# Attention scores of a whole image on eight TensorE tiles in four PSUM banks, and the projection bias added in the MLP

**Profile.** The page is one execution under the profiler, slowest core; times in us unless marked ns, Lnnn a source line. Parts: engine busy times, 40 slices in busy tenths (PEclk is TensorE's granted clock), DMA queues, the critical chain, the costliest instruction groups (busy, mean ns, idle before and its releaser), DMA issues.

```text
span 504.1 us, 21443 instructions
## 1 busy us (share of the span) xinstructions
PE 461.7 (92%) x9630; PEld 351.5 (70%) x9630; DVE 380.6 (75%) x549; ACT 294.8 (58%) x437; POOL 379.5 (75%) x376
## 2 busy tenths in 40 slices
PE   0766999999999999999999999996999999999995
PEld 0534877877877887887887877785566766667664
DVE  2765897898898888889889889793477667776652
ACT  1234567647656556566566665534666777667761
POOL 2658989979979979979979888840588888888830
PEclk9997999999999999999999999999899999999999
DMA  8201442411411411511110110100002311320333
GB/s 164 63 1 33 118 98 53 107 25 41 110 25 34 117 25 29 123 25 28 40 25 23 44 25 24 44 4 3 1 19 71 85 42 46 85 72 18 85 90 81
DMA packets 9986, 27.04 MB, mean 54 GB/s; under 512 B 3368, under 2 KB 3368, under 8 KB 7976
## 3 DMA queue, kind: packets, MB, share of 16 engines
q1 hardware_dynamic: 9896, 25.68, 21.4%
HBM read 9.15 MB, written 8.39 MB: 35 GB/s over the span
## 4 chain that ended last, share of the span: by engine, by line
PE 80%; ACT 9%; DMA 4%; DVE 3%; SPq 1%; issue 1%; ACTq 0%; DVEq 0%
PE work L686 27%; PE outs L686 18%; PE scores L686 13%; PE trans L686 8%; PE trans L782 6%; ACT kT L603 4%; PE scores L822 4%; PE work L701 3%; ACT qT L605 3%; DMA params<-in_params 2%; DMA kX<-kT 2%; PE outs L810 1%; SPq L277 1%; ACT probsT L638 1%; SPq L269 1%
## 5 line engine op out<-in xcount | busy, mean ns | idle before, releaser
L367 POOL TENSOR_TENSOR probs<-probs,negmax 128x1024 f32<-128x1024 f32 x64 | 124.4, 1945 | 27.0 <-DVE negmax L482 27.0
L333 POOL TENSOR_TENSOR stat_rstd<-stat_var,minus_half 128x8 f32<-128x8 f32 (+1 forms) x62 | 104.9, 1691 | 5.0
L476 DVE TENSOR_TENSOR probs<-scores,bias 128x1024 f32<-128x1024 f32 x64 | 78.1, 1220 | 27.3 <-PE scores L686 27.2
L638 ACT ACTIVATE probsT<-trans 128x1024 f32<-128x1024 f32 x64 | 65.5, 1023 | 27.0 <-PE trans L782 27.0
L338 POOL TENSOR_TENSOR xn<-x,stat_mean 128x256 f32<-128x256 f32 (+1 forms) x91 | 77.2, 866 | 4.1
L482 DVE TENSOR_REDUCE negmax<-probs 128x16 f32<-128x1024 f32 x64 | 78.1, 1220 | 2.2
L686 PEld LDWEIGHTS work<-params,probs 128*64 128x64 f32 x2048 | 62.2, 138 | 23.5 <-DVE x L570 20.5
L686 PE MATMUL scores<-kX,qT 32*64 32x128 f32 x2048 | 71.4, 276 | 7.4 <-DVE probs L476 4.6
L686 PEld LDWEIGHTS outs<-vX,probsT 128*64 128x64 f32 x2048 | 65.3, 138 | 13.7 <-issue 9.4
L782 PEld LDWEIGHTS trans<-ident,probs 128*128 128x128 f32 x512 | 56.2, 142 | 26.0 <-issue 13.0
L686 PE MATMUL outs<-vX,probsT 128*64 128x34 f32 x2048 | 72.1, 225 | 2.4 <-ACT probsT L638 1.4
(11 more groups left out here) (63 smaller groups left out, 656.2 us busy)
## 6 DMA issues: line engine op xcount, KB each, us to landing
kX<-kT SPq DMA_DIRECT2D x124, 64.0 KB, 2.0
x<-in_x SPq DMA_DIRECT2D x32, 224.0 KB
out<-x SPq DMA_DIRECT2D x28, 224.0 KB
x<-in_x SPq DMA_DIRECT2D x32, 32.0 KB
out<-x SPq DMA_DIRECT2D x28, 32.0 KB
out<-x SPq DMA_DIRECT2D x16, 56.0 KB
params<-in_params SPq DMA_DIRECT2D x1, 741.5 KB, 11.7
out<-x SPq DMA_DIRECT2D x16, 8.0 KB
```

The source lines that it names most:

```text
L333: nc.gpsimd.tensor_tensor(stat_rstd[:, cols], stat_var[:, cols], minus_half[:, cols], ALU.pow).then_inc(ln_rstd, pieces)
L367: nc.gpsimd.tensor_tensor(e, e, top, ALU.add).then_inc(shifted, 1)
L476: nc.vector.tensor_tensor(e[:, :].rearrange("q (u a m) -> q a u m", u=2, a=2), scores[:, :].rearrange("q (a u m) -> q a u m", a=2, u=2), b ...
L638: nc.scalar.activation(probsT[n % 2][:, :], trans[:, :], ACT.Exp)\
```

**Starting point.**

| what | us |
|---|---|
| median of 3 runs | 505.39 (505.28 to 506.8) |
| profiled execution, its own time | 505.93 |
| its span | 504.1 |
| TensorE matmul (PE) busy | 461.7 (92%) |
| TensorE weight load (PEld) busy | 351.5 (70%) |
| VectorE (DVE) busy | 380.6 (75%) |
| GpSimd (POOL) busy | 379.5 (75%) |
| ScalarE (ACT) busy | 294.8 (58%) |
| share of PE on the chain that ended last | 80% |

**Task.**

```python
h = _ln(x, ln1_g, ln1_b)
h = jnp.roll(h, (-s, -s), axis=(1, 2))
win = _window_partition(h, w)                      # (32*16, 64, 64)
qkv = win @ qkv_w + qkv_b
...
attn = jnp.einsum('bnhd,bmhd->bhnm', q, k) * hd ** (-0.5)
attn = attn + bias.transpose(2, 0, 1)[None]
attn = attn.reshape(B, nW, nh, N, N) + mask[None, :, None]
attn = jax.nn.softmax(attn.reshape(nB, nh, N, N), axis=-1)
out = jnp.einsum('bhnm,bmhd->bnhd', attn, v).reshape(nB, N, C)
out = out @ proj_w + proj_b
...
x = x + out
h2 = _ln(x, ln2_g, ln2_b)
h2 = jax.nn.gelu(h2 @ fc1_w + fc1_b) @ fc2_w + fc2_b
return x + h2
```

**Change tried.** The scores of both pairs of an image are issued together, in odd steps, into four banks; pair k of the image takes the halves of the partitions in the order w ^ k, so that eight tiles are addressed in turn. The first two of these banks are also where the probabilities are transposed, which gives both sides new waits. The mask gets 128 more columns, for the turned halves of odd pairs. In even steps the fills go behind the transposes. The second half of the projection Y of a group is issued two steps later. The projection bias is added piece by piece, five pieces late in the attention phase and 27 in the MLP.

```diff
     if not first:
-        tasks += [(4.5, "Y", 0), (6.5, "Y", 1)]
+        tasks += [(6.5, "Y", 0)]
...
+        if g >= 2:
+            found.append((STEPS * g + 0.5, "Y", g - 2, 1))
...
+Y_BIAS_STEPS = [PAIRS - 2 * STEPS + i for i in range(4)] + [PAIRS - 2]
...
-                 ("bf2", C), ("rpb", HEADS * N), ("mask", 2 * P), ("proj", C), ("w1", 2 * P),
+                 ("bf2", C), ("rpb", HEADS * N), ("mask", 3 * P), ("proj", C), ("w1", 2 * P),
...
-        scores = psum("scores", 2)
-        trans = psum("trans", 2)
+        scores2 = psum("scores", 4)
+        scores = [scores2[:, 0:2 * BANK], scores2[:, 2 * BANK:4 * BANK]]
+        trans = scores[0]
...
             def bias_and_max(n):
                 k = n % 2
                 e = probs[n % 4]
-                dve.wait_ge(scores_ready, n + 1)
+                b = bias[:, 1:3, :] if k else bias[:, 0:1, :].to_broadcast([P, 2, BANK])
+                dve.wait_ge(scores_ready, n // 2 + 1)
...
             def sum2(s):
                 dve.wait_ge(ln_mean, MEANS + max(s - 3, 0))
+                dve.wait_ge(y_biased, s + 1)
                 row_sum(x[:, s * PIECE:(s + 1) * PIECE], s % PIECES)
-            def add_y_bias(g, half):
-                dve.wait_ge(ln_centred, PIECES * (g + 1))
-                dst = x[:, g * ROW + half * 2 * PIECE:][:, 0:2 * PIECE].rearrange("q (a f) -> q a f", f=C)
-                nc.vector.tensor_tensor(dst, dst, y_bias[:, :].unsqueeze(1).to_broadcast([P, 2 * WIN, C]),
+            def add_y_bias(s):
+                dve.wait_ge(y_added, COUNT["Y", s // PIECES, 1])
+                dst = x[:, s * PIECE:(s + 1) * PIECE].rearrange("q (a f) -> q a f", f=C)
+                nc.vector.tensor_tensor(dst, dst, y_bias[:, :].unsqueeze(1).to_broadcast([P, WIN, C]),
                                         ALU.add).then_inc(y_biased, 1)
...
-                if n < PAIRS and n % STEPS in (3, 5):
-                    add_y_bias(n // STEPS, (n % STEPS - 3) // 2)
+                if n in Y_BIAS_STEPS:
+                    add_y_bias(Y_BIAS_STEPS.index(n))
...
                 if s + 4 < S:
                     sum2(s + 4)
+                if s + 5 < S:
+                    add_y_bias(s + 5)
...
                 squares_of(n)
-                for kind, of, i in tasks_at(n):
-                    take(kind, of, i)
+                if n % 2:
+                    for kind, of, i in tasks_at(n):
+                        take(kind, of, i)
                 if 0 <= n - TR < PAIRS:
                     exp(n - TR)
                 if 0 <= n - OUT < PAIRS:
                     copy_oT(n - OUT)
+                if n % 2 == 0:
+                    for kind, of, i in tasks_at(n):
+                        take(kind, of, i)
...
-            def score(n):
-                image, k = divmod(n, 2)
+            def score(image):
                 two = image % 2
...
-                if n:
-                    pe.wait_ge(scores_taken, n)
+                if image:
+                    pe.wait_ge(scores_taken, 2 * image)
+                if image > 1:
+                    pe.wait_ge(probsT_ready, 2 * image - 2)
                 for u in range(2):
                     for p in range(2):
-                        at = (2 * k + u) * P + p * N
-                        for w in range(2):
-                            for hh in range(2):
-                                rows = slice(32 * (2 * w + hh), 32 * (2 * w + hh + 1))
-                                out = scores[w * N:(w + 1) * N, hh * BANK + u * 256:][:, 0:256]\
-                                    .rearrange("q (h p m) -> q p h m", h=2, p=2)[:, p]
-                                done = mm(out, qT[two][rows, at:at + N], kX[two][rows, :, at:at + N])
+                        for k in range(2):
+                            at = (2 * k + u) * P + p * N
+                            for w in range(2):
+                                half = w ^ k
+                                for hh in range(2):
+                                    rows = slice(32 * (2 * w + hh), 32 * (2 * w + hh + 1))
+                                    out = scores[k][half * N:(half + 1) * N, hh * BANK + u * 256:][:, 0:256]\
+                                        .rearrange("q (h p m) -> q p h m", h=2, p=2)[:, p]
+                                    done = mm(out, qT[two][rows, at:at + N], kX[two][rows, :, at:at + N])
                 done.then_inc(scores_ready, 1)
-            def transpose_probs(n):
+            def transpose_probs(n, image):
                 pe.wait_ge(shifted, n + 1)
+                pe.wait_ge(scores_taken, 2 * image + 1)
...
             for n in range(PAIRS + TAIL):
-                if n + 1 < PAIRS:
-                    score(n + 1)
+                if n % 2 and n + 1 < PAIRS:
+                    score((n + 1) // 2)
                 if 0 <= n - PV < PAIRS:
                     weigh(n - PV)
-                for kind, of, i in tasks_at(n):
-                    fill(kind, of, i)
+                if n % 2:
+                    for kind, of, i in tasks_at(n):
+                        fill(kind, of, i)
                 if 0 <= n - TR < PAIRS:
-                    transpose_probs(n - TR)
+                    transpose_probs(n - TR, min((n + 1) // 2, PAIRS // 2 - 1))
                 if 0 <= n - OUT < PAIRS:
                     transpose_o(n - OUT)
+                if n % 2 == 0:
+                    for kind, of, i in tasks_at(n):
+                        fill(kind, of, i)
```

More of the change, by code:

```diff
@@ L58, in shift_masks @@
             out[wj % 2, :, v, wj // 2, :] = np.where(differ, NEG, 0.0)
-    return out.reshape(P, 2 * P)
+    straight = out.reshape(P, 2 * P)
+    turned = np.concatenate([straight[N:], straight[:N]])
+    return np.concatenate([straight[:, :P], turned], 1)
 TR, PV, OUT = 1, 2, 3
@@ L87, in all_tasks @@
             found.append((STEPS * g + s, kind, of, i % GI))
+    found.append((PAIRS + 0.5, "Y", GROUPS - 2, 1))
     return found + [(PAIRS + OUT + 0.5, "Y", GROUPS - 1, w) for w in range(2)]
@@ L192, in build @@
         hidden = [[probs[2 * i + half] for half in range(2)] for i in range(2)]
-        xT2_bank = [scores[:, 0:BANK], scores[:, BANK:2 * BANK]]
+        xT2_bank = [scores[1][:, 0:BANK], scores[1][:, BANK:2 * BANK]]
         fc1_bank = [trans, outs2]
@@ L461, in _ @@
                     .to_broadcast([P, HEADS, 2, N])
-                m = mask[:, j * P:(j + 1) * P].rearrange("q (p m) -> q p m", p=2).unsqueeze(1)\
-                    .to_broadcast([P, HEADS, 2, N])
                 for at in ((0, 1), (2,))[j]:
+                    m = mask[:, at * P:(at + 1) * P].rearrange("q (p m) -> q p m", p=2).unsqueeze(1)\
+                        .to_broadcast([P, HEADS, 2, N])
                     nc.vector.tensor_tensor(
@@ L473, in bias_and_max @@
                 e = probs[n % 4]
-                dve.wait_ge(scores_ready, n + 1)
+                b = bias[:, 1:3, :] if k else bias[:, 0:1, :].to_broadcast([P, 2, BANK])
+                dve.wait_ge(scores_ready, n // 2 + 1)
                 nc.vector.tensor_tensor(
                     e[:, :].rearrange("q (u a m) -> q a u m", u=2, a=2),
-                    scores[:, :].rearrange("q (a u m) -> q a u m", a=2, u=2),
-                    bias[:, k:k + 2, :].rearrange("q u (a m) -> q a u m", a=2), ALU.add)\
+                    scores[k].rearrange("q (a u m) -> q a u m", a=2, u=2),
+                    b.rearrange("q u (a m) -> q a u m", a=2), ALU.add)\
                   .then_inc(scores_taken, 1)
@@ L521, in add_y @@
                 dve.wait_ge(work_ready["Y"], COUNT["Y", of, w])
-                dve.wait_ge(y_biased, 2 * (of + 1))
                 rows = x[:, of * ROW:(of + 1) * ROW]
@@ L619, in _ @@
             act.wait_ge(biases_summed, 1)
-            nc.scalar.activation(bqkv[:, 1:2], scores[:, 1:2], ACT.Copy).then_inc(params_ready, 1)
-            nc.scalar.activation(v_bias[:, :], scores[:, 2:3].to_broadcast([P, P]), ACT.Copy)\
+            nc.scalar.activation(bqkv[:, 1:2], scores2[:, 1:2], ACT.Copy).then_inc(params_ready, 1)
+            nc.scalar.activation(v_bias[:, :], scores2[:, 2:3].to_broadcast([P, P]), ACT.Copy)\
               .then_inc(params_ready, 1)
-            nc.scalar.activation(bqkv[:, 0:1], scores[:, 0:1], ACT.Copy, scale=float(HD) ** -0.5)\
+            nc.scalar.activation(bqkv[:, 0:1], scores2[:, 0:1], ACT.Copy, scale=float(HD) ** -0.5)\
               .then_inc(params_ready, 1)
-            nc.scalar.activation(bf1[:, :], scores[:, 3:5], ACT.Copy).then_inc(params_ready, 1)
+            nc.scalar.activation(bf1[:, :], scores2[:, 3:5], ACT.Copy).then_inc(params_ready, 1)
             act.wait_ge(zeroed, 2)
@@ L637, in exp @@
                 act.wait_ge(trans_ready, n + 1)
-                nc.scalar.activation(probsT[n % 2][:, :], trans[:, :], ACT.Exp)\
+                nc.scalar.activation(probsT[n % 2][:, :], trans, ACT.Exp)\
                   .then_inc(probsT_ready, 1)
@@ L739, in _ @@
             for t in range(3):
```

(24 more changed lines are left out.)

**Forecast.** TensorE was taken to bound both phases. 505.4 us - 29 (shorter scores) + 13 (wait for the exponential) + 1 (GpSimd) + 1 (VectorE) + 1 (parameter load) = 492.4 us; 8 times in 10 between 480 and 505.

**Outcome.** About level: a run takes 0.45% less time than it did.

| what | before | after |
|---|---|---|
| median of 20 runs, us | 506.76 (505.28 to 508.89) | 505.10 (500.75 to 512.09) |
| ratio after to before, 95% interval | | 0.9955 (0.9933 to 0.9977) |
| profiled execution: span, us | 504.1 | 505.7 |
| its mean granted clock | 0.989 | 0.975 |

The change makes the kernel faster by 0.45%, about 2.3 us (0.0045 x 506.8; the medians lie 1.7 us apart), where 13 us were forecast. The ratio leaves out two runs of after, at 510.31 and 512.09 us, which lie more than 1.5% above its fastest. The profiled execution of after took 507.5 us, 2.4 us above its median, so its losses are a little larger than the typical ones.

The account below looks back on a forecast made before the run.

Parts of the forecast that it names:

- 3 us of other costs: Three allowances of 1 us each: work left to GpSimd, VectorE's bias adds in the MLP, and the larger parameter load at the start.
- Eight tiles overlap, down to 18 ns per instruction: In the scores: if eight tiles overlap as four do, an image's 64 instructions take about 1.16 us instead of 2.06.
- All of the saving on the chain that sets the time: TensorE's shorter scores remove 0.9 us per image, 29 us over 32 images, all of it on the chain.
- The wait of the product for its exponential: In even steps about 0.9 us of work remains to cover a 1.02 us exponential; 0.4 us per image, 13 us in all.
- Nothing for any other wait or for the clock: The sum's only costs were 13 us for the exponential and 1 us each for GpSimd, VectorE and the parameter load.
- VectorE and TensorE taking turns, the way to slower: Transposes and scores wait for bias adds; at 1.3 us per image instead of 0.4, about 521 us; slower had chance 0.14.
- The projection bias added in the MLP: VectorE gains 27 half-size adds in the MLP, about 17 us, mostly fitting beside TensorE; 1 us allowed.

**Why the prediction was right in direction and wrong in size.**

The change was forecast to gain 13 us, from 505.4 to 492 us, as 29 us less TensorE work against 13 us of waits for the exponential and 3 us of other costs. It gained 2.3 us: 505.1 us, ratio 0.9955 (0.9933 to 0.9977), outside the range of 480 to 505 by 0.1 us.

**The main cause.** The saving came, and TensorE lost it again in waits and at a lower clock, most of it in places for which the sum had nothing. In the profiles the scores took 31.5 us less. Idle time of TensorE grew by 22.5 us, of which 7.8 us stand ahead of the product that was forecast to wait and 14.7 us elsewhere, and the other matmuls took 6.0 us longer. In 14 of 28 images the period was 9.0 us where 9.50 us was the mean before, 0.5 us less, where 13 us over 32 images had been 0.4 us each. The other 14 took 12.7 us more in all, nine of them at a wait for keys.

What the waits are worth was measured in part. In even steps only the output transposes and the V fill stand between the probability transposes and the product that needs their exponential; with that exponential halved the ratio went from 0.9955 to 0.9796 (8.1 us). With the waits for the spread keys taken out it was 0.9892 (3.2 us, with a wide interval, 0.9831 to 0.9952). With the QK fill issued ahead of the product, which shortens the loop of scores, product, QK fill, copies and key transfers, it was 0.9808 (7.4 us). That swap also removes 5.4 us of waits ahead of V, of which 4.2 us were there before, so it is not a measure of the key loop alone. The swap and the halved exponential together gave 0.9659 (15.0 us), nearly the sum of the two.

**Eight tiles overlap, down to 18 ns per instruction: right.** An image's scores were forecast at 1.16 us where they took 2.06; the timeline has 1.13 us from the first score to the first product behind it (205.65 to 206.78), 0.93 us less, or 30 us over 32 images by estimate, where 29 were forecast. The 2048 score instructions went from 71.4 to 39.9 us. This agrees with the Trainium skill, "TensorEngine Tiling (Array Packing)", section "Available Configurations", which lists eight tiles for 32 rows by 64 columns.

**All of the saving on the chain that sets the time: nearly right.** With the tiles used in an order that made the scores 13.1 us longer, the kernel took 10.2 us more. TensorE's work still counts for most of its length.

**The wait of the product for its exponential: right in kind, too large, and not the error.** It was put at 0.4 us per image, 13 us. The timeline has 0.27 us in 26 of the images, the idle time ahead of products grew by 7.8 us in all, and halving the exponential won 8.1 us. This term was 5 us too large, so the others missed by more than the whole shortfall.

**Nothing for any other wait or for the clock: the step that failed.** Beside the exponential's 13 us the sum had 1 us each for GpSimd, for VectorE in the MLP and for the larger parameter load (TensorE waited 0.5 us longer for it, 15.4 to 15.9). It had no term for the keys, for the other waits of the shared banks or for a lower clock. In their place the profiles show:
- Ahead of the scores 10.8 us more idle time, of which 5.9 us is for key transfers (1.1 to 7.0). The prediction did not look at this loop, though scores of before already waited for keys, 1.1 us in matmuls and 7.4 us in weight loads. Before, an image took 9.5 us and covered it; at 9.0 us a last transfer of 3.5 us instead of the median 2.0 sticks out. Taking the waits for keys out won 3.2 us after the change and 1.4 us before it (ratio 0.9973, 0.9953 to 0.9993), so what the change added is about 2 us by these runs, and the intervals are wider than that.
- Ahead of the same scores 2.3 us for an exponential: the new bank sharing lets scores start only when the transposed probabilities have been read, and in steps without a fill nothing covers it, 0.99 us each at 73.80 and 319.87 us.
- Ahead of V 1.2 us and ahead of transposes 2.3 us, 2.0 of the latter in one place, where VectorE was late.
- Matmuls other than scores 6.0 us longer, at a lower granted clock. The mean granted clock was 0.975 over the profiled span, 0.989 before. Of the runs of after below 510 us, the ten at 0.985 and above have a median of 503.4 us and the seven at 0.979 and below one of 505.9 us.

**VectorE and TensorE taking turns, the way to slower: a small part.** It was priced at 1.3 us of waits per image. Transposes waited 2.3 us in the whole kernel, nearly all in one place, with four additions of the projection bias in consecutive steps. With these spread over the attention phase the wait went from the profile, and the ratio was 0.9956.

**The projection bias added in the MLP: no gain, no visible cost.** With it put back in the attention phase the ratio was 0.9923 (0.9890 to 0.9956), against 0.9955. TensorE was busy 40.00 of 40 us in two MLP stretches before and after.

What stays open: how much of the lower clock is a loss of its own and how much follows from the waits, since no run changed one without the other; and how much of the 7.4 us of the swap belongs to the new schedule, since it was not tried in the kernel before. That the new waits beyond the forecast one make up the shortfall rests on the profiles, which are one execution each; the runs price only some of them.

**What to carry to other kernels.**

When a stage on the limiting engine is shortened, list every loop that was hidden under the old period, with its slack. The small waits already in the profile point to them: 1.1 us for keys in the kernel before became 7.0. Work that is merged into one step leaves the other step bare: whatever stood between a producer and its consumer there, and covered a 1.02 us exponential, is gone. Before such a change is judged, try the order of issue; issuing the QK fill ahead of the product won 7.4 us, three times what the change itself did.

**What the runs showed of the hardware.**

- Eight tiles of 32x64 took 17.7 ns per instruction on average (64 in 1.13 us, with 128 columns each), against 32 ns on four. The Trainium skill, "TensorE: Matmul & The Clock Gate", section "Wait — 56ns, not 53.3ns?", has starts never closer than about 25 ns; for matmuls on different tiles this trace is below that, and the measurement decides.
- Two sets of four tiles, used one after the other, took 1.54 us per image where one set used twice took 2.06: the second set starts before the first has finished (busy time 53.0 us against 71.4 in all).
- Additions of the projection bias (128x512, both inputs in SBUF) took 0.68 us in the MLP, and 1.39 to 2.28 us in four consecutive steps of the attention phase. Each of these four started while GpSimd worked on a tile of 128x512 or 128x1024, and ended 0.54 to 0.56 us after GpSimd did (the first ran from 266.04 to 267.43 us, GpSimd's to 266.89). That goes with the Trainium skill, "SBUF — State Buffer", section "SBUF: two separate sides", by which a VectorE operation with two SBUF inputs and a GpSimd operation take a shared pair of ports in turn. Beside GpSimd's 1.65 us instruction on 128x8 tiles the additions were not held up: 0.68 us, in the MLP and for the four spread over the attention phase. There the measurement decides.
- After TensorE had stood idle for 2.0 us the granted clock was half from 276 to 282.6 us, and groups of matmuls took 1.7 to 1.8 times as long (a product 1.92 us against 1.13, eight transposes 1.83 against 1.04). In the run with the exponential halved TensorE stood idle for 2.03 us ahead of transposes in the same part of the schedule, and the granted clock stayed at 1.00 there.
